# Attention similarities from rounded and low pieces stacked on 128 rows, and two of four low table groups on GpSimd, in a product-key memory layer

## The edit

The similarities were one f32 matmul over 128 rows of a pair of heads' queries, with the keys in the half of rows that belongs to the head and zeros in the other (k_ks, k_qs). After the change the 128 rows hold the rounded and the low piece of one head's query (q2), against the rounded key twice (khigh, rows 0 to 63 copied to rows 64 to 127) in one fp32r matmul and the low key over zeros (klow) in another, with the mask between them. The pieces are made by ScalarE (rounded query and keys), VectorE (low query, low keys) and GpSimd (second copy of the rounded keys). The two fourths of k_tlow that VectorE made at jp 25 and 30 are made by GpSimd at jp 23 and 31, and the attention steps are set two tiles later. What turns beyond that is only semaphores.

```diff
--- before.py
+++ after.py
@@ -832,12 +832,13 @@
     PER_TURN = splits(JT)
     PARTS = QUADS // B
 
-    PART_AT = ((11, 13), (19, 25), (26, 27), (29, 30))
+    PART_AT = ((11, 13), (19, None), (26, 27), (29, None))
+    POOL_LOW_AT = {23: 1, 31: 3}
     SCORES_AT = 28
     VECTOR_HIGH = ()
 
-    ATT = [dict(sim=9 + 4 * it, peak=10 + 4 * it, exp=12 + 4 * it, turn=13 + 4 * it, copy=14 + 4 * it, out=15 + 4 * it,
-                add=16 + 4 * it) for it in range(TT)]
+    ATT = [dict(sim=11 + 4 * it, peak=12 + 4 * it, exp=14 + 4 * it, turn=15 + 4 * it, copy=16 + 4 * it, out=17 + 4 * it,
+                add=18 + 4 * it) for it in range(TT)]
     with ExitStack() as c:
         def sb(name, shape, dt=F32):
             return c.enter_context(nc.sbuf_tensor(f"k_{name}", shape, dt))
@@ -869,8 +870,10 @@
         zleft = sb("zleft", [P, 2, TT])
         zp = sb("zp", [P, 2, P // TT, TT], BF16)
         zr = sb("zr", [P, P], BF16)
-        ks = sb("ks", [P, 2, S])
-        qs = sb("qs", [P, B, S])
+        kf = sb("kf", [D, S])
+        khigh = sb("khigh", [P, S], F32R)
+        klow = sb("klow", [P, S], F32R)
+        q2 = sb("q2", [P, B, 2, S], F32R)
         vp = sb("vp", [P, TT, D])
         pr = sb("pr", [P, 2, S])
         pt = sb("pt", [P, S])
@@ -880,8 +883,8 @@
         s = {x: sem(x) for x in (
             "xturned", "xhigh", "xlow", "zpieces", "zinv", "finals", "pool", "scores", "sscopy", "ranked", "cands", "offsets",
             "tops", "zexp", "abready", "abturned", "hi", "lo", "pieces", "zready", "exp", "weight", "whigh", "vhigh", "wlow", "thigh",
-            "tlow", "product", "kvcopy", "qready", "qcopy", "zrow", "zrcopy", "zbcast", "kready", "vproj", "vready",
-            "sim", "peaked", "prob", "probt", "ptcopy", "attout", "added", "firstlow", "dve")}
+            "tlow", "product", "kvcopy", "qready", "qcopy", "zrow", "zrcopy", "zbcast", "vproj", "vready",
+            "sim", "peaked", "prob", "probt", "ptcopy", "attout", "added", "firstlow", "tlowpool", "kmade", "khigh", "ktwice", "klow", "qlow", "dve")}
         block = c.enter_context(nc.Block())
 
         def VP(m):
@@ -980,6 +983,19 @@
                 high_ready(pool, g)
                 r = g % RING
                 G.tensor_tensor(wlow[:, r, :], wt[:, r, :], whigh[:, r, :].bitcast(F32), ALU.subtract).then_inc(s["wlow"], 1)
+
+            def keys_twice(m):
+
+                pool.wait_ge(s["khigh"], m + 1)
+                pool.wait_ge(s["wlow"], split_before((m + 1) * JT + 8) if m < N - 1 else N * PER_TURN)
+                G.tensor_copy(khigh[D:P, :], khigh[0:D, :].bitcast(F32)).then_inc(s["ktwice"], 1)
+                pool.wait_ge(s["ktwice"], m + 1)
+
+            def table_low(hd, q):
+
+                raw, high, low = table_parts(hd, q)
+                pool.wait_ge(s["thigh"], (hd - 1) * QUADS + q + 1)
+                G.tensor_tensor(low, raw, high.bitcast(F32), ALU.subtract).then_inc(s["tlowpool"], 1)
 
             raw, high, low = half_table(t, 1)
             G.tensor_tensor(low, raw, high.bitcast(F32), ALU.subtract).then_inc(s["firstlow"], 1)
@@ -995,8 +1011,13 @@
                             offsets(n + 1)
                         if jp == 27:
                             inverse_pieces(n + 1)
+                    if n and jp == 8:
+                        keys_twice(n - 1)
                     if split(jp):
                         low_weights(n * JT + jp)
+                    if n // B + 1 < H and jp in POOL_LOW_AT:
+                        table_low(n // B + 1, n % B * PARTS + POOL_LOW_AT[jp])
+            keys_twice(N - 1)
 
         @block.tensor
         def _(pe):
@@ -1053,7 +1074,8 @@
                         pe.wait_ge(t["loaded"][hd % 2], 16 * (hd // 2) + 16)
                     if split(jp):
                         if hd:
-                            pe.wait_ge(s["tlow"], table_split_before(hd, jp) + 1)
+                            before = table_split_before(hd, jp)
+                            pe.wait_ge(s["tlowpool"] if before % 2 else s["tlow"], before // 2 + 1)
                         elif jp >= JT // 2:
                             pe.wait_ge(s["firstlow"], 1)
                         high_ready(pe, g)
@@ -1098,7 +1120,7 @@
                         pe.wait_ge(s["kvcopy"], m + 1)
                         pe.wait_ge(s["prob"], 4 * m)
                     else:
-                        pe.wait_ge(s["kready"], m + 1)
+                        pe.wait_ge(s["kmade"], m + 1)
                 last = T.matmul(VP(m)[:, x * D:(x + 1) * D], kvs[:, x * P:(x + 1) * P], t["wo"][:, m // B, :],
                                 start=True, stop=True)
                 if x == TT - 1:
@@ -1110,15 +1132,17 @@
                 w = (it + 1) * P
                 hd, b = m // B, m % B
                 if i == 0:
-                    pe.wait_ge(s["qcopy"], hd // 2 * B + b + 1)
-                    pe.wait_ge(s["kready"], m + 1)
+                    pe.wait_ge(s["qcopy"], 2 * (hd // 2 * B + b) + 2)
+                    pe.wait_ge(s["qlow"], 2 * (hd // 2 * B + b) + 2)
+                    pe.wait_ge(s["ktwice"], m + 1)
+                    pe.wait_ge(s["klow"], m + 1)
                 to = places(m, it)[0]
+                tokens = q2[:, b, hd % 2, it * P:w]
                 if 0 < 4 * m + i and m < N - 1:
                     pe.wait_ge(s["prob"], 4 * m + i)
-                if it:
-                    T.matmul(to[:, 0:w - P], qs[:, b, it * P:w], ks[:, hd % 2, 0:w - P], start=True, stop=True)
-                T.matmul(to[:, w - P:w], qs[:, b, it * P:w], ks[:, hd % 2, w - P:w], start=True, stop=False)
-                T.matmul(to[:, w - P:w], identb[:], cmask[:], start=False, stop=True).then_inc(s["sim"], 1)
+                T.matmul(to[:, 0:w], tokens, khigh[:, 0:w], start=True, stop=False)
+                T.matmul(to[:, w - P:w], identb[:], cmask[:], start=False, stop=False)
+                T.matmul(to[:, 0:w], tokens, klow[:, 0:w], start=False, stop=True).then_inc(s["sim"], 1)
 
             def prob_turn(m, it):
 
@@ -1273,7 +1297,16 @@
             def copy_query(n):
 
                 act.wait_ge(s["qready"], n // B // 2 * B + n % B + 1)
-                A.activation(qs[:, n % B, :], X[:], ACT.Copy, scale=D ** -0.5).then_inc(s["qcopy"], 1)
+                for j in range(2):
+                    A.activation(q2[0:D, n % B, j, :], X[j * D:(j + 1) * D, :], ACT.Copy, scale=D ** -0.5).then_inc(s["qcopy"], 1)
+
+            def round_keys(m):
+
+                act.wait_ge(s["kmade"], m + 1)
+                if m:
+                    act.wait_ge(s["ktwice"], m)
+                    act.wait_ge(s["klow"], m)
+                A.activation(khigh[0:D, :], kf[:], ACT.Copy).then_inc(s["khigh"], 1)
 
             def copy_kv(m):
 
@@ -1331,6 +1364,8 @@
                             if m // B % 2 == 0:
                                 copy_query(m)
                             zr_copy(m)
+                        if jp == 8:
+                            round_keys(m)
                         for it, at in enumerate(ATT):
                             if jp == at["exp"]:
                                 att_exp(m, it)
@@ -1351,6 +1386,7 @@
                         high_weights(g)
             zr_copy(N - 1)
             copy_kv(N - 1)
+            round_keys(N - 1)
             for it in reversed(range(TT)):
                 att_exp(N - 1, it)
                 if it < TT - 1:
@@ -1469,8 +1505,20 @@
 
                 e.wait_ge(s["kvcopy"], m + 1)
                 e.wait_ge(s["zbcast"], m + 1)
-                rows = slice(m // B % 2 * D, (m // B % 2 + 1) * D)
-                V.tensor_tensor(ks[rows, m // B % 2, :], Y[rows, :], kvs[D:P, :], ALU.mult).then_inc(s["kready"], 1)
+                if m:
+                    e.wait_ge(s["khigh"], m)
+                V.tensor_tensor(kf[:], Y[D:P, :], kvs[D:P, :], ALU.mult).then_inc(s["kmade"], 1)
+
+            def low_keys(m):
+
+                e.wait_ge(s["khigh"], m + 1)
+                V.tensor_tensor(klow[0:D, :], kf[:], khigh[0:D, :].bitcast(F32), ALU.subtract).then_inc(s["klow"], 1)
+
+            def low_query(n, j):
+
+                e.wait_ge(s["qcopy"], 2 * (n // B // 2 * B + n % B) + j + 1)
+                V.scalar_tensor_tensor(q2[D:P, n % B, j, :], X[j * D:(j + 1) * D, :], D ** -0.5,
+                                       q2[0:D, n % B, j, :].bitcast(F32), ALU.mult, ALU.subtract).then_inc(s["qlow"], 1)
 
             def scale_values(m):
 
@@ -1513,8 +1561,7 @@
             for at in sorted(STEPS):
                 for step, i in STEPS[at]:
                     step(0, i)
-            for half in range(2):
-                ch.add(V.memset(ks[half * D:(half + 1) * D, 1 - half, :], 0.0))
+            ch.add(V.memset(klow[D:P, :].bitcast(F32), 0.0))
             ch.add(V.memset(zp[:, :, 3:, :], 0.0))
             weights(0)
             ch.wait()
@@ -1524,8 +1571,12 @@
                     if m >= 0:
                         if jp == 7:
                             scale_keys(m)
```

(5 more changed lines are left out.)

## The program it belongs to

```python
q = (x @ Wq).reshape(b, n, HEADS, DIM) * DIM ** (-0.5)
kv_scores, indices = _pk(x, Wq_pk, pk_keys)          # softmax over the 16 best of 4096 pair scores
ind = indices + offsets[None, None, :, None]
k = jnp.einsum('bnhk,bnhkd->bnhd', kv_scores, keys_table[ind])
v = jnp.einsum('bnhk,bnhkd->bnhd', kv_scores, values_table[ind])
sim = jnp.einsum('bihd,bjhd->bhij', q, k)
sim = jnp.where(causal, sim, neg)
attn = jax.nn.softmax(sim, axis=-1)
out = jnp.einsum('bhij,bjhd->bhid', attn, v)
out = out.transpose(0, 2, 1, 3).reshape(b, n, HEADS * DIM)
return out @ Wo
```

## Where the time went without the edit

| | |
|---|---|
| time, median of 3 runs | 807.44 us (807.29 to 818.65) |
| the profiled execution | 809.16 us, span of its slowest core 807.4 us |
| cores | 799.9 to 807.4 us, granted clock 0.977 to 0.988 |
| busy share of the span | PE 95%, VectorE 87%, ScalarE 81%, GpSimd 75% |
| busy from 200 to 700 us | PE 495.7, PE weight loads 342.8, VectorE 467.7, ScalarE 459.9, GpSimd 435.5 of 500 us |

### Its profile

One profiled execution on the slowest core, in us unless ns is written; L12 is line 12 of the kernel. 1 busy time (PEld: TensorE's weight loads), 2 busy tenths in 40 slices (PEclk: granted clock), 3 DMA queues, 4 the chain that ended last, 5 costly groups with the idle time before them and its releaser, 6 DMA issues. The chain is left out here.

```text
span 807.4 us, 14505 instructions; the slowest of 8 cores (799.9 to 807.4 us)
## 1 busy us (share of the span) xinstructions
PE 766.3 (95%) x4208; PEld 536.7 (66%) x4208; DVE 699.0 (87%) x2018; ACT 656.9 (81%) x1348; POOL 601.7 (75%) x697
## 2 busy tenths in 40 slices
PE   7778889999999999999999999999999999998886
PEld 6737556767676767666767676767676767676565
DVE  6786799999999999999999999999999997755546
ACT  6532789999999999899999999989899999975540
POOL 1542599898888898978888889898989898863410
PEclk9998899999999999999999999999999999999989
DMA  8200000020002000200020002000200000000000
GB/s 234 89 1 1 1 1 0 1 106 1 2 1 106 1 1 2 105 2 1 2 105 1 1 1 105 1 1 2 105 2 0 1 1 2 1 1 1 1 1 14
DMA packets 4520, 20.23 MB, mean 25 GB/s; under 512 B 2207, under 2 KB 2790, under 8 KB 3386
## 3 DMA queue, kind: packets, MB, share of 16 engines
q1 hardware_dynamic: 4442, 19.30, 6.8%
HBM read 19.04 MB, written 0.26 MB: 24 GB/s over the span
## 5 line engine op out<-in xcount | busy, mean ns | idle before, releaser
L982 POOL TENSOR_TENSOR k_wlow<-k_w,k_whigh 128x512 fp32r<-128x512 f32 x384 | 495.6, 1315 | 77.2 <-ACT k_whigh L1271 77.2
L1461 DVE SCALAR_TENSOR_TENSOR k_w<-bank,k_ew 128x512 f32<-128x512 f32 x512 | 346.0, 680 | 27.8 <-PE bank L1068 12.3
L1267 ACT ACTIVATE k_ew<-bank 128x512 f32<-128x512 f32 x512 | 302.8, 603 | 14.0 <-PE bank L1037 12.8
L1271 ACT ACTIVATE k_whigh<-k_w 128x512 fp32r<-128x512 f32 x384 | 244.7, 637 | 35.9 <-DVE k_w L1461 34.1
L1060 PE MATMUL bank<-k_whigh,k_thigh 128*128 128x512 f32 x384 | 215.9, 562 | 2.9 <-ACT k_kvs L1283 2.9
L1037 PE MATMUL bank<-k_pieces,k_sel 128*128 128x512 f16 x512 | 197.0, 386 | 3.9 <-DVE k_w L1461 3.5
L1068 PE MATMUL bank<-k_wlow,k_thigh 128*128 128x512 f32 x384 | 154.8, 403 | 0.0
L1065 PE MATMUL bank<-k_whigh,k_tlow 128*128 128x512 f32 x384 | 154.1, 401 | 0.0
L1063 PE MATMUL bank<-k_w,k_table 128*128 128x512 f32 x256 | 133.5, 603 | 0.0
L1037 PEld LDWEIGHTS bank<-k_pieces,k_sel 128*128 128x128 f16 x512 | 53.7, 105 | 85.2 <-issue 49.0
L1060 PEld LDWEIGHTS bank<-k_whigh,k_thigh 128*128 128x128 f32 x384 | 74.7, 195 | 25.3 <-issue 16.7
(11 more groups left out here) (303 smaller groups left out, 1123.5 us busy)
## 6 DMA issues: line engine op xcount, KB each, us to landing
k_table<-in_table SPq DMA_DIRECT2D x8, 2048.0 KB, 8.5
k_sel<-in_pair_sel SPq DMA_DIRECT2D x1, 512.0 KB
wtab<-in_w_tables SPq DMA_DIRECT2D x1, 288.0 KB, 3.1
bxcx<-in_ssm_bc SPq DMA_DIRECT2D x1, 256.0 KB, 3.9
wk<-in_wq_pk_keys SPq DMA_DIRECT2D x1, 256.0 KB, 5.3
out<-h SPq DMA_DIRECT2D x2, 128.0 KB, 2.0
e_w<-in_w SPq DMA_DIRECT2D x1, 130.0 KB
wq<-in_wq SPq DMA_DIRECT2D x1, 128.0 KB
```

Source lines behind the costliest of these rows:

```text
L982: G.tensor_tensor(wlow[:, r, :], wt[:, r, :], whigh[:, r, :].bitcast(F32), ALU.subtract).then_inc(s["wlow"], 1)
L1267: A.activation(ew[:, g % 4, :], Z[g % 4][:], ACT.Exp).then_inc(s["exp"], 1)
L1271: A.activation(whigh[:, g % RING, :], wt[:, g % RING, :], ACT.Copy).then_inc(s["whigh"], 1)
L1461: V.scalar_tensor_tensor(wt[:, g % RING, :], Z[g % 4][:], -SHIFT, ew[:, g % 4, :], ALU.is_ge, ALU.mult).then_inc(s["weight"], 1)
```

## A guess before measuring

The prediction took TensorE as the bound from 200 to 700 us, with little room on the other engines. TensorE's -4 to -7 us and +3 to +8 us from VectorE's crowded stretch and the tail summed near zero: 806 us, 796 to 817.

## Measured

Change in run time: +1.7%.

| | before | after |
|---|---|---|
| time, median | 808.29 us (4 runs) | 821.63 us (4 runs, 821.45 to 822.0) |
| ratio | | 1.0166, 95% interval 1.0147 to 1.0184 |
| mean span of the 8 cores | 803.2 us | 817.8 us |
| from the first k_w of a turn to that of the next, turns 2 to 14, mean | 39.89 us | 40.68 us |
| of these, turns that bring new queries (n = 2, 5, 6, 9, 10, 13, 14) | 39.82 us | 41.03 us |

The kernel is 1.66% slower, which is sure, though inside 2%. In some executions of any of these kernels the cores of one die run at a lower granted clock; medians hold them, ratios leave them out. The last four rows are worked out from the starts of the k_w operations in the traces, as means of the eight cores. Attention in turn n is that of turn m = n-1, and turns with new queries are those whose m lies in the first head of a pair; n = 1 is the eighth of them.

The account below looks back on a forecast made before the run.

Parts of the forecast that it names:

- VectorE's crowded stretch: Tiles jp 6 to 10, VectorE 4.96 and 4.58 of 5 us busy: added work there, with the tail, costs +3 to +8 us.
- a full stall of 1.2 us in each of 15 turns: Strongest slow case: VectorE's added work in jp 6 to 10 stalls TensorE fully, about 824 us; over 2% slower had chance 0.07.
- attention steps that leave the first 24 tiles: Attention steps set two tiles later take about 1 us of VectorE's work out of the first 24 tiles.
- The 0.7 us of work that the first 24 tiles were said to gain: VectorE's net added work in the first 24 tiles, 0.7 us, which may end up as a wait of TensorE.
- ScalarE's added work: ScalarE takes on 0.9 us; the product coming four tiles behind should cover most of the added work.
- VectorE's saving of 2.5 us a turn: VectorE gives up two k_tlow operations of 1.27 us, at jp 25 and 30: 2.5 us a turn.
- TensorE's gain: Ten f32 blocks (2.2 us a turn) become eight fp32r matmuls (1.75): 0.45 us a turn, -4 to -7 us in all.
- The low keys: VectorE's new operation on two SBUF operands of 512 columns, landing in jp 6 to 10, priced at about 1.7 us.
- The end of the layer: At the end of the memory layer the longer chain of keys costs about 1 us.

## Afterwards

### Why the prediction was wrong

806 us was forecast, 796 to 817, with gains and losses that cancel. The time rose from 808.3 to 821.6 us. The main cause is the work that makes the stacked query pieces, set at tiles 5 to 8, where VectorE had next to no room: in the eight turns that bring new queries, VectorE's two low query operations and ScalarE's second query copy cost about 1 us each turn, 8.2 us of 14.6. The longer chain of keys at the end of the layer is the second. With only the other two parts of the change (attention steps later, two low table groups on GpSimd) the kernel took 810.0 us, 0.18% more than before. In the mean of the cores' spans the whole is 14.6 us, of which 2.4 belong to those two parts and 12.2 to the new similarities:

- about 8.2 us in the eight turns that bring new queries, which take 41.03 us where the kernel with the two other parts alone has 40.00. With VectorE's two low query operations left out they took 40.46 us, and with ScalarE's second query copy left out too 40.03, the old figure. The two VectorE operations put into the kernel with old similarities raised them from 40.00 to 40.66 by themselves.
- 2.9 us at the end of the memory layer, to the end of the kernel.
- about 1 us in the other turns (40.27 against 40.16, and 37.3 against 36.9 in the last).

Point by point:

**VectorE's crowded stretch (forecast +3 to +8 us with the tail).** The mechanism was seen: the prediction put the stall in tiles 6 to 10, by two stretches in which VectorE was 4.96 and 4.58 of 5 us busy (the first of them holds k_w of tiles 3 to 7, mostly ahead of the new work), and named a full stall of 1.2 us in each of 15 turns, 824 us, as the strongest way to be slower. That this is near the 821.6 us is in part luck: the runs show 1.2 us in eight turns, 0.3 in the others and 3.3 at the end. The forecast itself discounted the stall by an average. The steps that failed are two. First, low keys and low queries were set off against the k_tlow operations given up at tiles 25 and 30, and against attention steps that leave the first 24 tiles; but time freed late does not pay for time spent early. The 0.7 us of work that the first 24 tiles were said to gain are the low keys (1.7) less the attention steps (1.0), and the low queries are missing from them: with these its own prices give 2.1 us in a turn that has them. Measured are 0.79 us for the low keys, 1.38 for two low queries, and 0.6 us that the other two parts of the change alone free up to tile 24. In the turns with new queries k_w is 1.75 us later in its turn than before at tile 9, and 1.2 at the end of the turn. This is VectorE of core 0 in one of them, after the change (start, us, line, operation), without a gap anywhere:

```profile
294.08 0.68 DVE L1497 SCALAR_TENSOR_TENSOR k_w<-bank,k_ew 128x512 f32<-128x512 f32 x1
294.79 0.68 DVE L1520 SCALAR_TENSOR_TENSOR k_q<-bank,k_q 64x512 fp32r<-64x512 f32 x1
295.50 0.61 DVE L1439 MAX8 k_best<-k_rest 128x8 f32<-128x64 f32 x4
296.03 0.67 DVE L1497 SCALAR_TENSOR_TENSOR k_w<-bank,k_ew 128x512 f32<-128x512 f32 x1
296.73 0.69 DVE L1510 TENSOR_TENSOR k_kf<-bank,k_kvs 64x512 f32<-64x512 f32 x1
297.46 0.35 DVE L1439 MAX8 k_best<-k_rest 128x8 f32<-128x64 f32 x2
297.84 0.69 DVE L1497 SCALAR_TENSOR_TENSOR k_w<-bank,k_ew 128x512 f32<-128x512 f32 x1
298.56 0.69 DVE L1520 SCALAR_TENSOR_TENSOR k_q<-bank,k_q 64x512 fp32r<-64x512 f32 x1
299.29 0.69 DVE L1497 SCALAR_TENSOR_TENSOR k_w<-bank,k_ew 128x512 f32<-128x512 f32 x1
```

From one k_w to the next are 1.95, 1.81 and 1.45 us. In the same turn of the kernel before, with no low queries between, they were 1.13, 1.68 and 0.6:

```profile
290.02 0.69 DVE L1461 SCALAR_TENSOR_TENSOR k_w<-bank,k_ew 128x512 f32<-128x512 f32 x1
290.63 0.60 DVE L1403 MAX8 k_best<-k_rest 128x8 f32<-128x64 f32 x4
291.15 0.67 DVE L1461 SCALAR_TENSOR_TENSOR k_w<-bank,k_ew 128x512 f32<-128x512 f32 x1
291.85 0.68 DVE L1473 TENSOR_TENSOR k_ks<-bank,k_kvs 64x512 f32<-64x512 f32 x1
292.56 0.35 DVE L1403 MAX8 k_best<-k_rest 128x8 f32<-128x64 f32 x2
292.83 1.27 DVE L1461 SCALAR_TENSOR_TENSOR k_w<-bank,k_ew 128x512 f32<-128x512 f32 x2
```

Second, ScalarE's added work (0.9 us a turn) was said to be covered by the four tiles between scores and product. Its second query copy, 0.59 us at tile 5 ahead of the exponential of a tile, cost 0.43 us in each of the turns that have it: left out on top of the low queries, this took them from 40.46 to 40.03 us.

**VectorE's saving of 2.5 us a turn.** The operations did leave VectorE (its busy time fell from 467.5 to 446.8 of 500 us with this part alone), but the turns stayed at their length to 0.01 us and the ratio was 1.0044 (1.0000 to 1.0087). The saving turned into VectorE waiting for TensorE, which sets the pace from about tile 25 to the end of a turn. Letting VectorE wait later, by moving its last add one tile on, changed nothing either (1.0184 against 1.0166, with intervals that overlap). The prediction gave this saving no price of its own, which was right, but used it to balance the low keys.

**TensorE's gain (forecast 0.45 us a turn, 4 to 7 us).** The size was near: from one start to the next, the similarities and masks of a turn hold TensorE about 2.4 us before and 2.05 after, so some 0.35 us are saved. No gain reached the time: the turns without new queries went from 40.16 to 40.27 us when the new similarities came in. TensorE now waits 0.5 us a turn for the low keys before the first of them, which is more than the saving; that this wait is what ate it is read from the trace and was not tested by itself. The attention steps set later were counted as relief only, and cost something too: alone, they made the kernel 813.0 us, ratio 1.0054.

**The low keys were over-priced.** 1.7 us was taken from the k_tlow operations; they measured 0.79 us.

**The end of the layer (forecast +1 us).** It is 3.3 us from the last k_w to the last add, and these rows of core 0 show how. Keys go from VectorE to ScalarE to GpSimd one after the other, and TensorE stands still for the last of them:

```profile
737.30 0.69 DVE L1510 TENSOR_TENSOR k_kf<-bank,k_kvs 64x512 f32<-64x512 f32 x1 [4.75 <-ACT k_kvs L1316]
...
737.32 1.10 PE L1124 MATMUL bank<-k_wo,k_kvs 128*128 128x64 f32 x8 [0.69 <-ACT k_kvs L1316]
738.03 0.63 ACT L1309 ACTIVATE k_khigh<-k_kf 64x512 fp32r<-64x512 f32 x1 [0.76 <-DVE k_kf L1510]
738.69 0.68 DVE L1515 TENSOR_TENSOR k_klow<-k_kf,k_khigh 64x512 fp32r<-64x512 f32 x1 [0.69 <-ACT k_khigh L1309]
738.72 1.12 POOL L991 CAST k_khigh<-k_khigh 64x512 fp32r<-64x512 f32 x1 [5.05 <-ACT k_khigh L1309]
...
740.10 0.47 PE L1143 MATMUL bank<-k_khigh,k_q 128*128 128x512 f32 x1 [1.67 <-POOL k_khigh L991]
```

After that TensorE's granted clock falls to 0.50 on this core (the clock stands third from the end of a row):

```profile
735.00:740.00 5.00, 2.74 (x17) 1.51 (x15) 1.80 (x3) 1.23 (x2) 1.12 (x1) 1.00 0.00 0
740.00:745.00 5.00, 4.43 (x22) 3.43 (x23) 3.30 (x16) 2.67 (x9) 0.00 (x0) 0.67 0.00 0
745.00:750.00 5.00, 5.00 (x26) 5.00 (x26) 1.57 (x9) 2.61 (x7) 0.00 (x0) 0.50 0.00 0
```

The clock fell on seven of eight cores, and the stretch from the last k_w to the last add took 15.3 us on the one that kept it and up to 18.6 on the others, 17.1 in the mean; before it was 13.8 at full clock on all. So 1.5 us are the longer chain and 1.8 the clock. With 14 useless matmuls in the gap the clock stayed at 1.0 on every core. They reached 1.3 us past the gap, so that the stretch took 16.6 us, and the kernel as a whole was no faster (824.2 us).

What stays open: each part's ratio is uncertain by some 0.3 to 0.7%, and the split in single microseconds rests on one profiled execution of each kernel. That the low queries cost 0.57 us a turn when taken from the changed kernel and 0.66 when put into the other is the measure of how far they add up. The second query copy was taken out only together with the low queries. That work moved to a place with room would save the change was not tried.

### What to carry to other kernels

Where engines work in order through one woven list, a balance of busy time over the whole loop says nothing of a move: look at the tiles where the work lands and at those it leaves, ask of each which engine sets the pace there, and count a saving as nothing unless it is on that engine, and a loss at up to its full size (here 1.4 us of added work cost 0.6 a turn). Work that only some turns do has to be priced for those turns. At the end of a loop, where nothing else is left to run, a chain that gains two engines costs most of its added length (1.5 us here), and the idle time of TensorE can cost as much again by its clock.

### What the runs showed of the hardware

TensorE's clock. An idle stretch of 1.67 us, with 0.69 us before it, was followed by a granted clock of 0.50, which is the lower of its two levels (1.2 GHz against 2.4), on seven of eight cores, on two of them for only some 3 us. The first seven transposing matmuls behind it took 1.75 us in all on a core whose clock had fallen, and 1.11 on the one that kept it. With the gap filled the clock stayed at 1.00 on all eight. The Trainium skill, "TensorE: Matmul & The Clock Gate", section "What's actually happening", says that the gate passes clock pulses by how busy the engine has been of late; the kernels with the gap open and with the gap filled agree.

Two engines at one operand. VectorE's k_tlow, which reads two operands from SBUF, took from 0.53 to 1.67 us for the same 128 x 384 on core 0 of the kernel before, while k_w, which reads one of its two from PSUM, took 0.67 to 0.69 each time. GpSimd's copy of the rounded keys took 0.61 us in the turns and 1.12 at the end, where it started 0.03 us after VectorE's low keys, which read two operands from SBUF. The Trainium skill, "SBUF — State Buffer", section "SBUF: two separate sides", has the two engines share a pair of ports that one holds for a whole instruction while the other is blocked, for VectorE operations with two SBUF inputs. These durations agree with it; no run was made for it alone.
